# Router's exponentials ahead of a copy and a silu on ScalarE; gate and up of two chunks of the fourth shared group ahead of the expert tiles

## What was changed

On ScalarE router_exp() goes ahead of high(3) and silu(4). Gate and up of chunks 18 and 19, and their silu, high, hidden and low parts, go ahead of the expert tiles; their down products stay behind. The waits that guard the banks are moved along (AHEAD is 18), and gate(20) and up(20) take the places that gate(18) and up(18) had among the last expert tiles.

```diff
@@ def gate(n) on TensorE
                 wait(pe, done("b_t"), n - 1)
-                if n >= AHEAD:
+                if n >= AHEAD + 2:
                     wait(pe, done("e_h"), FIT)
@@ def up(n)
                 wait(pe, done("b_t"), n - 1)
-                if n >= AHEAD:
+                if n >= AHEAD + 2:
+                    wait(pe, done("e_h"), FIT)
                     wait(pe, done("e_xt" if n % 2 == 0 else "e_ht"), FIT)
@@ def slot_turn(i)
                 if i == 0:
-                    wait(pe, done("b_t"), AHEAD - 1)
+                    wait(pe, done("b_t"), AHEAD + 1)
@@ def expert_in(i)
                 if i < 2:
-                    wait(pe, done("b_t"), AHEAD - 1 + i)
+                    wait(pe, done("b_t"), AHEAD + 1 + i)
@@ def unit_turn(i)
                 if i == 0:
-                    wait(pe, done("b_t"), AHEAD - 1)
+                    wait(pe, done("b_t"), AHEAD + 2)
@@ TensorE's order
             gate(17)
             down(15)
+            gate(18)
+            up(18)
             down(16)
+            gate(19)
+            up(19)
             down(17)
...
             expert_out(FIT - 2)
-            gate(18)
+            gate(20)
             unit_turn(FIT - 1)
-            up(18)
+            up(20)
             expert_out(FIT - 1)
-            gate(19)
-            up(19)
             shared_tail(NG - 2, 0, bank[7])
-            gate(20)
-            up(20)
             down(18)
@@ ScalarE's order
+            router_exp()
             high(3)
             silu(4)
-            router_exp()
             for n in (5, 6):
...
-                if n == AHEAD - 1:
-                    high(n)
+
+            silu(18)
+            high(17)
+            silu(19)
+            high(18)
 
             slot_rows(0)
...
                 if i == 0:
+                    high(19)
                     shared_out(NG - 2)
...
             expert_rows(FIT - 2)
-            silu(18)
+            silu(20)
             expert_rows(FIT - 1)
 
-            silu(19)
-            high(18)
-            silu(20)
-            high(19)
             silu(21)
             high(20)
@@ VectorE's order
             hidden(17)
             low(16)
+            hidden(18)
             low(17)
+            hidden(19)
+            low(18)
 
             for i in range(FIT):
...
-            hidden(18)
-            hidden(19)
-            low(18)
-            shared_add(NG - 2, 0, bank[7])
             hidden(20)
             low(19)
+            shared_add(NG - 2, 0, bank[7])
             shared_add(NG - 2, 1, bank[7])
```

## The program it belongs to

```python
x = hidden_states.reshape(-1, h)                     # 2048 x 256
probs = softmax(x @ Wr)                              # 8 experts
routing_weights, selected = top_k(probs, 2)
C = einsum('tk,tke->te', routing_weights, one_hot(selected, E))
expert_out = vmap(lambda wg, wu, wd: _swiglu(x, wg, wu, wd))(Wg, Wu, Wd)   # silu(x@wg)*(x@wu)@wd, width 176
moe_out = einsum('te,eth->th', C, expert_out)
shared = sigmoid(x @ Wsg) * _swiglu(x, Sg, Su, Sd)                         # width 704
out = moe_out + shared
```

## The kernel as it stood

| what | value |
|---|---|
| time, median of 3 runs | 557.72 us (556.2 to 557.98) |
| profiled execution: time, span | 557.22 us, 555.5 us |
| TensorE busy | 477.5 us, 86% |
| VectorE, ScalarE, GpSimd busy | 298.1, 235.6, 182.7 us |
| TensorE idle before the router's counting product, 110.04 | 2.72 us |
| TensorE idle before a gate product at 121.99 (for VectorE's product behind slots()) | 2.63 us |
| TensorE idle before the first matmul of down(17), 167.23 | 0.65 us |
| TensorE idle 170.5 to 173.2, before the first expert tile | busy 0.00 of 2.70 us |
| TensorE's granted clock 176 to 180, 184 to 188 | 0.50, 1.00 |
| TensorE busy 291.5 to 301.7, behind the experts | 0.36 of 10.20 us, DMA share 1.04 |

### One profiled run, no edit

The page is one execution under the profiler, slowest core; times in us unless marked ns, Lnnn a source line. Parts: engine busy times, 40 slices in busy tenths (PEclk is TensorE's granted clock), DMA queues, the critical chain, the costliest instruction groups (busy, mean ns, idle before and its releaser), DMA issues. The chain is left out here.

```text
span 555.5 us, 8310 instructions
## 1 busy us (share of the span) xinstructions
PE 477.5 (86%) x2688; PEld 373.3 (67%) x2688; DVE 298.1 (54%) x658; ACT 235.6 (42%) x473; POOL 182.7 (33%) x216
## 2 busy tenths in 40 slices
PE   0786789789996999999992968899799999999995
PEld 0454558568774777777782756777678878778784
DVE  2578978573341434434331698898944444443342
ACT  0354445232322554554430358988752333323322
POOL 2555213036561444444434646783210000000000
PEclk9999889999997999999996989999899999999998
DMA  7982045622223243343149201200000001000011
GB/s 283 352 271 57 4 105 125 149 66 87 86 79 103 80 147 124 109 135 116 53 95 194 40 2 29 58 2 2 1 0 1 1 1 38 0 28 11 0 39 38
DMA packets 35126, 43.18 MB, mean 78 GB/s; under 512 B 10800, under 2 KB 29104, under 8 KB 34960
## 3 DMA queue, kind: packets, MB, share of 16 engines
q1 hardware_dynamic: 29824, 26.78, 17.0%
q0 software_dynamic: 4560, 13.54, 8.9%
q10 hardware_dynamic: 704, 2.38, 1.2%
HBM read 26.05 MB, written 16.63 MB: 77 GB/s over the span
## 5 line engine op out<-in xcount | busy, mean ns | idle before, releaser
L2049 POOL DMA_INDIRECT rows_y<-y_e,target x39 | 37.5, 962 | 68.1 <-ACT y_e L1259 67.1
L1410 DVE TENSOR_TENSOR h_sb<-s_sb,wide 128x512 f32<-128x512 f32 x32 | 22.0, 688 | 68.6 <-PE wide L400 53.8
L845 PE MATMUL wide<-wx,xe 128*128 x156 | 55.3, 479 | 1.2 <-ACT xe L1246 1.2
L1018 ACT ACTIVATE s_sb<-wide 128x512 f32<-128x512 f32 x32 | 19.1, 598 | 79.9 <-PE wide L400 79.9
L398 PE MATMUL wide<-f_xt,w_hi 128*128 128x512 f32 (+1 forms) x128 | 51.3, 401 | 0.5 <-DVE f_xt L1359 0.5
L400 PE MATMUL wide<-f_xt,w_lo 128*128 128x512 f32 (+1 forms) x128 | 49.9, 390 | 0.0
L399 PE MATMUL wide<-f_xt,w_hi 128*128 128x512 f32 (+1 forms) x128 | 49.8, 389 | 0.0
L2042 POOL DMA_INDIRECT slots_x<-xn,slot x32 | 31.8, 995 | 45.3 <-DVE slot L1746 27.8
L398 PE MATMUL wide<-xt,ws_hi 128*128 128x512 f32 x88 | 37.5, 427 | 2.9 <-DVE s_sb L1673 2.9
L845 PEld LDWEIGHTS wide<-wx,xe 128*128 128x128 f32 x156 | 30.1, 197 | 12.8 <-issue 3.3
L1221 ACT ACTIVATE s_sb<-wide 128x512 f32<-128x512 f32 x24 | 14.3, 597 | 51.5 <-PE wide L400 43.8
(11 more groups left out here) (237 smaller groups left out, 1208.8 us busy)
## 6 DMA issues: line engine op xcount, KB each, us to landing
slots_x<-fill SPq DMA_DIRECT2D x1, 5070.0 KB, 24.2
x_in<-slots_x SPq DMA_DIRECT2D x19, 260.0 KB, 2.8
stage<-in_ffn_w SPq DMA_DIRECT2D x8, 384.0 KB, 3.4
stage<-in_moe_w SPq DMA_DIRECT2D x6, 384.0 KB, 6.8
x_sb<-rows_y POOLq DMA_DIRECT2D x4, 512.0 KB, 9.0
x_sb<-rows_y POOLq DMA_DIRECT2D x2, 768.0 KB, 8.5
wx<-in_moe_w SPq DMA_DIRECT2D x10, 128.0 KB, 2.5
ctxv<-in_ctx_v ACTq DMA_DIRECT2D x1, 1024.0 KB, 7.6
```

The costliest lines, as they stand in the source:

```text
L845: mm = pe.matmul(bank[i % 2][:, 0:GU], xe[:, i % 3, kk * P:(kk + 1) * P], wx[:, bass.ds(at_expert[i] + kk * GU, GU)], start=kk == 0, stop= ...
L1018: act.activation(s_sb[:, c % 2, :], bank[c % 2][:, :], ACT.Silu).then_inc(done(p + "silu"), 1)
L1410: dve.tensor_tensor(h_sb[:, c % 2, :], s_sb[:, c % 2, :], bank[2 + c % 2][:, :], ALU.mult) .then_inc(done(p + "t"), 1)
L2049: pool.indirect_dma_start(out=rows_y, out_offset=bass.IndirectOffsetOnAxis(ap=target[:, i:i + 1], axis=0), in_=y_e[:, i % 4, :], in_offset ...
```

## Forecast, written ahead of the run

The prediction took the serial router chain to start the expert tiles and the adding DMA to bound the stretch behind them. Gains of 3.3 and 2.6, less small new waits, made 5.5 us: 552.2 us, range 549.3 to 555.6.

## Measured

The edit saved 1.2% of the run time.

The changed kernel took 550.01 us (median of 4 runs, 549.87 to 550.56) beside 556.96 us of the kernel before (median of 4, 555.44 to 557.98). The ratio is 0.9879, 95% interval 0.9852 to 0.9907: faster by 6.95 us. The span of the profiled execution went from 555.5 to 548.4 us.

A forecast was written before the change was run, and what follows sets the result against it.

The forecast's parts named there:

- the router's gain: Router to first expert rows: exponentials moved ahead bring the slot numbers and the scatter 4.3 us earlier.
- The first term: VectorE's 4.91 us wait for the exponentials: about 1.9 remain, including a table load of 1.28, so 3.0 us are saved.
- the second: Next table load on ScalarE: done early instead of following h_lo, another 1.3 us saved.
- TensorE's front: Ahead of the expert tiles: old work ends 4 to 6 us before 170.25, 5.5 us of matmuls added, first transpose 2.3 to 4.3 earlier.
- The clock at the first expert tiles: First expert products: the 3.01 us wait nearly gone, so no slow clock; 1.36 for each of two products, about 2.6 us.
- the gain of the expert stage: Start of the expert tiles: 3.3 us from the earlier start plus 2.6 from the clock, less some for new small waits.
- Nothing came back behind the experts: Behind the experts: the 5.5 us taken out only lengthen TensorE's idle time, as the adding DMA sets its end.
- The way to a slower kernel: Router's gain misses the scatter, 5.5 us stand before the experts, the gap takes only part: about 559.5 us; chance of slower 0.04.

## Afterwards

### Why the prediction was right, and which of its terms were off

**The main cause: the router's exponentials.** Moved alone, they gave 550.69 us beside 557.25 (median of 15 runs of the kernel before, taken with the experiments). That is 6.6 us (95% interval 4.3 to 8.5), nearly all of the full change's 6.95. The router, the slot numbers, the scatter of the tokens and the load of the first rows are one serial chain that starts the expert tiles. The exponentials stood in it behind a copy that waited 3.50 us for TensorE and behind a silu. Counted from the router's start, the first scatter came 5.4 us earlier in each of the three kernels that had the exponentials moved (20.77 to between 15.31 and 15.35), and not in the one that moved only the chunks (20.73).

With the exponentials alone the first transpose of the expert tiles came 6.6 us earlier (74.50 to 67.92), more than the first scatter. Most of the rest is on GpSimd: from the start of the first of the 32 scatters to that of the last it took 48.1 us in the profiled execution of the kernel before, and 47.2 to 47.3 in those of the four other kernels, the one with the exponentials in their old place among them. So this 0.9 us does not come from the exponentials; its cause is open.

**The size of the router's gain was put too low.** The prediction took 3.0 us at the exponentials and 1.3 at the next table load, 4.3 together. The first term measured 4.41 us (VectorE's wait for the exponentials, 4.91 to 0.50), the second 1.01 (its wait for silu(5) ahead of the slot numbers, 2.00 to 0.99); together 5.42, which is what the first scatter gained. The first was mis-sized because the sum kept a table load of 1.28 us between VectorE's result and the exponentials. In the changed kernel the load ran at 97.40, while ScalarE had nothing to do, and ended 1.0 us before that result. Inside the chain it costs nothing there.

On the cost of a load the Trainium skill ("ScalarE: Activation LUTs", section "What ACT_TABLE_LOAD costs") gives 1283 ns plus a drain of about 1380 ns. Here the load is 1.28 us, but no drain shows: in the kernel before, silu ended at 102.52, the load began at 102.53 and the exponential at 103.83. The measurement decides, 1.3 us for the switch.

**TensorE's front was lightened by more than was allowed.** The prediction had TensorE done with its old work 4 to 6 us before 170.25, and the first transpose at 169 to 171. With the exponentials alone TensorE stood ready at 164.49 (167.98 less its wait of 3.49); counted from the router's start that is 7.1 us earlier than before (64.43 beside 71.49). Of this, 5.5 us came with the slot numbers: the gate product that waits for VectorE behind them started at 17.76 and not 23.23. The other 1.6 came behind it: in the kernel before the 5 us from there ran at a granted clock of 0.66, with the exponentials moved at 1.00. That term was left out of the sum. With the 5.5 us of new matmuls the first transpose of the full change was at 167.88, 5.4 us earlier (5.7 from the router's start) and not 2.3 to 4.3.

**The clock at the first expert tiles was right in kind and size.** The prediction has the first four expert products slow, but the x4 of its row is four matmuls, one product; its sum rightly takes two. Forecast were 2.6 us. From the first transpose to the third expert product it took 7.67 us before, 7.64 with the exponentials alone, and 5.26 with the full change: 2.4 us. TensorE had idled 3.01 and 3.49 us ahead of the slow cases, with a granted clock of 0.50, that is 1.2 GHz, in the next stretch; in the full change it came straight from other matmuls. The Trainium skill ("TensorE: Matmul & The Clock Gate", Part 1 on the HAM clock gate) has idling put the array at half its clock and activity release it; the trace agrees.

**Why 552.2 was forecast and 550.01 came.** The forecast started from 557.72 us, the median of three runs; with the fourth run it is 556.96, and 0.8 of the 2.2 us is that. The other 1.4 is a gain of 6.95 and not 5.5. The third expert product came 8.1 us earlier, counted from the router's start, where the sum had 5.9 (3.3 and 2.6). Behind the experts 0.9 us of this was lost, as the DMA that adds the rows took 11.54 us and not 10.57, for which the prediction has no term. So the number is closer than its terms: the gain of the expert stage was put 2.2 us too low, and a longer DMA took part of the rest back. That is luck.

**What the moved chunks bring.** On top of the exponentials they delay the first transpose by 0.9 us and save the 2.4 at the clock, so 1.5 us at the third product. At x_turn 0.7 was left, as the adding DMA took 0.9 more. In measured medians that is 550.69 to 550.01, which the intervals don't tell apart: a gain of the whole kernel from the chunks is not shown. Moved alone they gave 555.45 us beside 557.25 (ratio 0.9958 to 1.0005), which is not shown either.

**Nothing came back behind the experts, as forecast.** TensorE idles there because the DMAs that add the rows hold x_turn. With the chunks left in that stretch and spare matmuls of equal number put ahead of the experts, the kernel took 549.96 us, against 550.01 with the chunks moved; TensorE's idle time there was 10.22 and 15.76 us. So the moved chunks act as filler for the gap ahead of the experts, and the work they take from behind is worth nothing. The way to a slower kernel that the prediction named, new matmuls ahead of the experts with a late scatter, did not come true even where the exponentials stayed late. There the new 5.5 us did not delay the first transpose (0.26 us earlier, from the router's start): they went for the most part into the gap of 3.01, the wait of 0.65 before down(17), and some 1.6 us that TensorE did not lose to a slow clock behind the slot numbers in that execution. The full clock at the expert tiles then gave 2.4 us.

### What to carry to other kernels

Look at what an engine does ahead of a small instruction that opens a long serial chain: here 0.5 us of exponentials stood behind a copy and a silu that nobody needed as soon, and moving them gave 6.6 us between medians, 5.4 of them seen on the chain itself. A gap of some microseconds on TensorE costs more than its length where the clock falls behind it: here matmuls moved into one of 3.5 us ended 0.9 us after the data could have been used and still gave 1.5 us net at the third expert product, though the time of the whole kernel does not show it clear of noise. Where a stretch is held by DMAs, count only what the removed work lets start earlier: here 5.5 us of matmuls taken out of it gave nothing.

### What the runs showed of the hardware that was not expected

The load of the exponential's table ran ahead of the wait for the operand (97.40, operand ready at about 99.7) in all three kernels with the exponentials moved (97.40, 98.41, 97.63), while the load for silu(5) in the kernel before ran only once its wait of 7.23 us was over, at 111.49. In the source the exponentials wait for one semaphore and silu for two. Whether that decides which of the two happens was not tried.

The same kind of stop was followed by a slow clock at different places: with the chunks alone the wait of 2.73 us at 110.89 was followed by a granted clock of 0.77 from 112 to 119, while in the kernel before, with 2.72 us at 110.04, that stretch had 1.00 and the slow one came behind the next stop, 0.66 from 122 to 127. Ahead of the second stop the lost time was taken back by a shorter wait; behind it nothing took it back.

The DMA on the chain behind the experts took 10.57 us in the kernel before, 11.54 with the full change, 10.63 with the exponentials alone, 10.35 with the chunks alone and 10.88 with the spare matmuls. Why it was longest in the full change stays open.
